# Four-layer graph network: in the third layer, POOL waits for each half chunk of gathers to land before it issues the next

## The edit

Ahead of the first gather of each half chunk but the very first, POOL waits on the semaphore of the half chunk before it, for the value that it has when all its eight gathers have landed.

```diff
                     e.wait_ge(S["ap"], 33 * (c - NX) + 1 + 2 * (j + 2))
                 sem = f"g_{2 * (c % NX) + j // 8}"
+                if not general and j % 8 == 0 and (c or j):
+                    c_, h_ = (c, 0) if j else (c - 1, 1)
+                    k = 2 * (c_ % NX) + h_
+                    e.wait_ge(S[f"g_{k}"], gathered_before(2, k) + 8 * CH * (c_ // NX + 1))
                 gather(xsv(c)[:, j, :], xt2, Si[:, c * CH + j:c * CH + j + 1], "to" if general else sem)
```

## What the kernel has to compute

```python
def _L2_gnn_ref(x, edge_idx, W_l, W_r, att, bias):
    gl = (x @ W_l).reshape(n, H, F_OUT)
    gr = (x @ W_r).reshape(n, H, F_OUT)
    s = jax.nn.leaky_relu(gl[src] + gr[dst], NEG_SLOPE)
    e = jnp.einsum('ehf,hf->eh', s, att)
    m = jax.ops.segment_max(e, dst, num_segments=n)
    p = jnp.exp(e - m[dst])
    denom = jax.ops.segment_sum(p, dst, num_segments=n)
    alpha = p / (denom[dst] + 1e-16)
    msg = alpha[:, :, None] * gl[src]
    out = jax.ops.segment_sum(msg, dst, num_segments=n)
    ...

x = _layernorm(x + _L0_gnn_ref(x, L0_gnn_weight, src, dst, edge_type_16), axis=-1)
x = _layernorm(x + _L1_gnn_ref(x, L1_gnn_beta, src, dst), axis=-1)
x = _layernorm(x + _L2_gnn_ref(x, edge_index, L2_gnn_W_l, ...), axis=-1)
x = _layernorm(x + _L3_gnn_ref(x, L3_gnn_W, ...), axis=-1)
```

## Where the time went without the edit

| what | value |
| --- | --- |
| time, median of 3 (lowest to highest) | 4774.98 us (4772.6 to 4775.85) |
| the profiled execution: its own time, its span | 4772.76 us, 4770.5 us |
| POOL, DVE, ACT, PE busy over the span | 72%, 58%, 35%, 31% |
| from 2700 to 2800 us (third layer): POOL, DVE, ACT, PE busy | 76.80, 84.92, 82.16, 86.69 us |
| same 100 us: granted TensorE clock, share of the DMA engines, GB/s | 0.97, 0.58, 213 |

### Its profile

How to read it: one execution, slowest core, us unless ns; L and a number is a source line. 1 busy time by engine, 2 the same in 40 slices (tenths; PEclk the granted TensorE clock), 3 DMA queues, 4 the chain that set the end, 5 groups by cost and what they waited for, 6 DMA issues and landing times.

```text
span 4770.5 us, 29140 instructions
## 1 busy us (share of the span) xinstructions
PE 1459.6 (31%) x6129; PEld 725.4 (15%) x6129; DVE 2758.7 (58%) x5205; ACT 1648.1 (35%) x3774; POOL 3428.6 (72%) x3538
## 2 busy tenths in 40 slices
PE   7721111000000000002678888888833020000003
PEld 3610000000000000001323333333323010000002
DVE  4684443115555555556378888888875454444444
ACT  2232222220111111112368888888843221122221
POOL 6777777776777777776577777777454777777776
PEclk9955555555555555556889999999966555555555
DMA  7222212223233333332245555555441222222222
GB/s 277 51 75 52 52 49 55 52 54 57 76 80 80 79 79 79 80 80 73 51 160 206 195 215 212 196 208 214 177 141 57 76 74 79 79 79 79 79 79 75
DMA packets 183561, 502.27 MB, mean 105 GB/s; under 512 B 91670, under 2 KB 94044, under 8 KB 167112
## 3 DMA queue, kind: packets, MB, share of 16 engines
q1 hardware_dynamic: 66584, 316.93, 17.4%
q0 software_dynamic: 114560, 181.19, 16.5%
q10 hardware_dynamic: 2224, 2.13, 0.2%
HBM read 185.63 MB, written 314.17 MB: 105 GB/s over the span
## 4 chain that ended last, share of the span: by engine, by line
POOL 22%; issue 10%; PE 6%; DVE 6%; ACT 5%; DMA 3%; DVEq 0%; ACTq 0%; POOLq 0%; SPq 0%
POOL AR L193 22%; DMA AR<-xt,Si 3%; PE ps L1373 3%; DVE AR L1522 2%; PE ps L1357 2%; ACT AR L1508 2%; ACT AR L1364 1%; DVE AR L1332 1%; ACT AR L1349 1%; PE ps L1227 0%; PE ps L1687 0%; PE ps L1388 0%; ACT AR L1381 0%; ACT AR L1503 0%; ACT AR L1467 0%
## 5 line engine op out<-in xcount | busy, mean ns | idle before, releaser
L193 POOL DMA_INDIRECT AR<-xt,Si x2496 | 2408.4, 965 | 807.4 <-issue 704.6
L193 POOL DMA_INDIRECT AR<-y,R x752 | 721.2, 959 | 234.3 <-issue 227.4
L1357 PE MATMUL ps<-AR,WLR 128*128 128x512 f32 x1248 | 620.1, 620 | 124.1 <-ACT AR L1364 124.1
L1522 DVE SCALAR_TENSOR_TENSOR AR<-AR,gf 128x390 f32<-128x390 f32 x780 | 483.5, 620 | 75.1 <-ACT AR L1508 72.0
L1833 DVE TENSOR_TENSOR AR<-AR,ps 128x2048 f32<-128x2048 f32 (+1 forms) x53 | 186.6, 3521 | 560.7 <-DMA AR<-xt,Si 560.7
L1508 ACT ACTIVATE AR<-AR 128x64 f32<-128x64 f32 x1664 | 498.4, 349 | 0.0
L1792 ACT COPY AR<-AR 128x2048 f32<-128x2048 f32 (+1 forms) x53 | 189.0, 3565 | 752.6 <-DVE AR L1851 752.6
L1364 ACT ACTIVATE AR<-ps 128x512 f32<-128x512 f32 x624 | 370.1, 593 | 85.6 <-PE ps L1357 84.4
L885 DVE SCALAR_TENSOR_TENSOR AR<-ps,AR 128x1024 f32<-128x1024 f32 x52 | 102.6, 1973 | 428.7 <-DMA AR<-xt,Si 428.1
L1159 PE MATMUL ps<-AR,ones 128*128 128x384 f32 (+1 forms) x6 | 3.7, 758 | 1071.0 <-DVE AR L1110 1071.0
L949 ACT ACTIVATE ps<-AR 128x17 f32<-128x17 f32 (+1 forms) x52 | 9.8, 188 | 856.8 <-DVE AR L936 829.5
(11 more groups left out here) (345 smaller groups left out, 3525.6 us busy)
## 6 DMA issues: line engine op xcount, KB each, us to landing
s<-AR SPq DMA_DIRECT2D x51, 3168.0 KB
s<-AR SPq DMA_DIRECT2D x51, 1024.0 KB, 4.0
AR<-xt,Si POOLq DMA_INDIRECT x2496, 2.5
s<-AR SPq DMA_DIRECT2D x53, 512.0 KB, 2.7
s<-AR SPq DMA_DIRECT2D x51, 528.0 KB, 2.8
y<-AR SPq DMA_DIRECT2D x24, 1024.0 KB, 4.1
AR<-y,R POOLq DMA_INDIRECT x752, 2.5
xt<-X SPq DMA_DIRECT2D x21, 224.0 KB, 3.1
```

The lines of the kernel that those rows point to most:

```text
L193: g.indirect_dma_start(out=o, out_offset=None, in_=table, in_offset=bass.IndirectOffsetOnAxis(ap=idx, axis=0)).then_inc(S[sem], 16)
L1357: t.matmul(PS[2 + k % 3][:], WLR[:, ch * P:(ch + 1) * P], XT2[:, u % 6, :], start=True, stop=True).then_inc(S["pm"], 1)
L1522: m = v.scalar_tensor_tensor(out=Sv[:, j, 0:HW], in0=Sv[:, j - 1, 0:HW], scalar=gf[:, c * CH + j:c * CH + j + 1], in1=Sv[:, j, 0:HW], op0= ...
```

## Expected

The prediction took POOL's gathers to bound the third layer by a small margin: 103 waits of 2.4 to 2.5 us, about 250 us, less perhaps 10 us, so 4775 + 240 = 5015 us, range 4960 to 5090 us.

## On the chip

The edit cost 10.1% of the run time.

The changed kernel takes 5254.58 us (median of 8 runs, 5250.4 to 5258.18), beside 4774.26 us before (8 runs). The ratio is 1.1005, with a 95% interval of 1.0993 to 1.1017: 480 us slower. The profiled execution has a span of 5260.9 us.

What follows compares the result with a forecast made beforehand.

Steps and rivals of the forecast that it cites:

- POOL sets the pace, so its waits show in full: Third layer: POOL's gathers, 1.30 us from start to start, lead by a small margin; any time POOL loses shows at the end.
- The time behind the last gather: End of the stage: nothing is moved behind the last gather; the four chunks that follow it are as long as before.
- VectorE's pace would hide the waits: Third layer, rival: POOL ahead by buffers, stage bound by VectorE, so the time stays at 4775 us; chance of same 0.03.
- The landings: Gather start to landing at each wait: 4.4 and 3.0 us, mean 3.7; less 1.25, 103 waits give about 250 us.
- POOL was taken to start again at the landing: At each of 103 waits: the next gather starts when the last one has landed, with no further time added.
- A little comes back by shorter gathers, perhaps 10 us: Third layer: VectorE and stores spread over a longer stage, so fewer gathers stretched beyond 0.944 us; perhaps 10 us back.
- A slower TensorE as a further cost: Third layer, rival: TensorE, idle more, granted a clock under 0.97 and becoming the pacer; then 5100 us; no separate chance given.

Runs made afterwards that it cites:

- fillers: Kernels with and without the change, first 51 stores cut to 198 KB, columns left out written by filler transfers after the last chunk: 5302.95 and 5136.4 us.

## Looking back

### Why the prediction was wrong in its size

The direction was right and the size half of what it was: 5015 us forecast with bounds of 4960 and 5090 us, 5254.58 us measured.

**POOL sets the pace, so its waits show in full.** Right. POOL's longer steps at the waits, 519 us, less 27 us for its other steps, which got shorter, give 492 us; the profiled executions are 490 us apart, the medians 480 us. The time behind the last gather stayed at 1367 to 1370 us, as was forecast. The idea that VectorE's pace would hide the waits failed: VectorE waited at all 103 half chunks, 703.5 us in all, against 143.3 us before.

**The landings were put at 4.4 us for one half, 3.0 us for the other, 2.4 to 2.5 us per wait beyond the old spacing.** This is the step that failed. The half for which VectorE had mostly waited before, the second, put at 4.4 us, took 3.22 us from gather to gather. The first, put near the median landing of 2.5 us because its data had been there before they were asked for, took 9.37 us. I carried landings over from a trace in which the stores lay elsewhere, without asking where the change would put the store of each chunk. The landing of 4.06 us in that trace was itself that of a gather 7.5 us behind a store.

**POOL was taken to start again at the landing.** That term was put at nothing, without a reason. The median landing stayed at 2.5 us, but an undisturbed wait lasted 2.7 to 2.8 us at first and 3.2 to 3.3 us in most of the stage, 0.2 to 0.8 us more. The landings put too high for such waits hid this: with the stores out of the way the kernel took 4951 us, less than the 5015 us forecast. Had the stores not met the gathers, the forecast would have been 64 us too high.

**The main cause, in numbers.** The change put the 3168 KB store of each chunk just ahead of the last gather of a first half, and POOL then waited some 10 us for that gather to land. The store is issued when VectorE has finished the chunk. Before, POOL ran ahead: the last gather of a first half started 10.6 us after that of the half ahead, and VectorE, released by that half's landing 4.06 us after its gather started, needed 8.5 us for eight columns. So the store came at 4.06 + 8.5 = 12.5 us after that gather's start, 1.9 us behind the last gather. Now the same landing releases both. VectorE starts 0.74 us ahead of POOL and needs 8.5 us to the store, POOL 8.8 us to its last gather, so the store is 1.1 us ahead. The gathers' queue then moved no packet for 3 us and shared the engines with 25 KB packets after that; the landing came after 10 us, and both engines stood still for it once per chunk. With the stores held back until that landing, the changed kernel took 4951 us and not 5255; with stores of a sixteenth of the bytes, issued at the same 1.1 us ahead, the waits cost 167 us in place of 480. Holding the stores back without the waits changed nothing (4771.6 us); there they mostly lay behind that landing already. So about 300 us of the 480 are the store, and about 180 are plain waits of 3.3 us in place of a spacing of 1.3 us, 103 times (208 us), less some 25 us for the other steps.

The Trainium skill states in "DMA: Bandwidth & Descriptors", section "Queues, rings and completion order", that each DMA engine goes round-robin between the queue rows that have work, at packet granularity. The trace agrees from 2917.7 us on: the packets of the two late gathers came in bursts of about one per DMA engine at 2917.7, 2918.8, 2919.7 and 2920.8 us, one step per store packet, which takes 0.95 us. It doesn't bear the rule out for the time before: from 2913.4 us, when the first of them was due, to 2916.7 us only the store moved, and why isn't shown.

**A little comes back by shorter gathers, perhaps 10 us.** Right in direction. A median of 0.944 us and a gap of 0.30 us add up to 1.24 us and not to the 1.30 us of a step, as the mean gather took 0.999 us, so there was more to give back. The mean fell to 0.959 us, and the steps without a wait took 27 us less. The reason given, less crowding by VectorE and the stores, isn't borne out: with small stores and no waits the mean was 1.018 us, and with only the waits inside a chunk it was 1.002 us, though VectorE was busy about 61 of 100 us instead of 84. What lengthens a gather instruction stays open.

**A slower TensorE as a further cost.** The granted clock did fall, from 0.97 to about 0.8 of full speed in the stage, and TensorE was busy 58 of 100 us instead of 88 (2900 to 3000 us). It didn't set the pace: with the stores held back the clock was 0.88 to 0.93, and the 179 us that remained are accounted for by POOL's steps alone (183 us), so the clock has no share that could be seen.

**The releaser named for POOL's long waits was not the cause.** The profile ends 389.6 us of them with ScalarE's scaling. With the stores moved and the buffers as they were, the same name stood at waits of 2.2 us in place of 10.1 us, and VectorE, waiting for the same data, named the gathers.

What stays open: a plain wait lasts 2.7 to 2.9 us inside the first six chunks and mostly 3.2 to 3.3 us from the one ahead of the seventh on, also with small stores. From there on the buffer waits stand ahead of the gathers and all engines run; which of the two adds the 0.5 us wasn't tried.

### What to carry to other kernels

A wait for a landing costs what the DMA engines do at that moment, not the median landing; ask which large transfer the same event will release, and whether it will be issued ahead of the transfer that is waited for. A wait that ties the issuing engine to its consumer can also fix the place of that transfer against the one waited for, and then the collision comes in every chunk. Where such a wait is needed, order the large transfer behind the landing: here that gave back 303 us, and cost nothing where no wait was.

### What the runs showed of the hardware

- One 3168 KB store in flight turned a gather's landing from 2.5 us into 10 us when the gather was issued 1.1 us behind it. Issued 9.6 us behind it, the gather was waited out in 3.2 us from start to start. A 198 KB store 1.1 us ahead left the longest landing at 3.5 us.
- A gather instruction that started 0.16 us ahead of the store's was not ahead of it in effect: the next gather could start only 8.31 us later. One that started 1.9 us ahead was. A gather's first packet came 1.65 us behind its start, a store's 0.82 us.
- The 51 fillers of 2970 KB, queued one behind another, took about 7 us each: in the kernel without the waits POOL waited 444.0 us for transfers to s at that place, instead of 95.5 us. A single store among gathers took 10.4 us from issue to landing; in a row one more costs less than that.
- Gather instructions on POOL took 0.959 us on average with the change and 0.999 us without, with the median at 0.944 us in both.
